# Gated cross attention: attention weights transposed by VectorE and DMA in place of TensorE, query and scores stages moved ahead

### What does this kernel compute?

```python
memory_proj = jnp.einsum('bme,de->bmd', memory, W_mem)
scores = jnp.einsum('bnd,bmd->bnm', hidden_states, memory_proj) / jnp.sqrt(jnp.float32(D))
attn = jax.nn.softmax(scores, axis=-1)
memory_context = jnp.einsum('bnm,bmd->bnd', attn, memory_proj)
gate_input = jnp.concatenate([hidden_states, memory_context], axis=-1)
gate = jax.nn.sigmoid(jnp.einsum('bnf,df->bnd', gate_input, W_gate) + b_gate)
fused = hidden_states + gate * memory_context
return _rmsnorm(fused, norm_w)
```

### Which lines change?

VectorE transposes each 32 by 32 block of the normalised weights in place (`dve.transpose`), into `blocks`. One DMA writes `blocks` to a tensor in memory, four more read it back with the blocks exchanged, into `swapped`; ScalarE and VectorE split `swapped` into `at`. This is done for the weights of groups 1 to 7; group 0 keeps the TensorE transpose (`first_transpose`). On TensorE, in all groups but the first and last, `stage_q` moves between `gate_x` and `gate_a` of slot 0 and `stage_scores` between `gate_x` and `gate_a` of slot 1; the lists of ScalarE and VectorE are rearranged to suit. `wt_raw`, used at the start only, now lies over `blocks` and `swapped`.

```diff
+Q = 32
+QB = P // Q
...
-        wt_raw = sb("wt_raw", [P, EC, D])
...
+        spare = sb("spare", [P, 2, QB, GB, Q])
+        blocks, swapped = spare[:, 0], spare[:, 1]
+        wt_raw = spare[:, :, :, :, :].rearrange("p a i b n -> p a (i b n)")
...
+        blocks_dram = nc.dram_tensor("blocks_dram", (QB, Q, QB, GB, Q), F32, kind="Internal").ap()
...
+            def swap_blocks(g):
+                sp.wait_ge(blocks_done, g)
+                sp.dma_start(blocks_dram.rearrange("i m j b n -> (i m) j b n"), blocks[:, :, :, :]).then_inc(blocks_out, 16)
+                sp.wait_ge(blocks_out, 16 * g)
+                for j in range(QB):
+                    sp.dma_start(swapped[j * Q:(j + 1) * Q],
+                                 blocks_dram[:, :, j].rearrange("i m b n -> m i b n")).then_inc(ld_swapped, 16)
...
                 store(g, 0)
+                if left > 1:
+                    swap_blocks(g + 1)
...
             def split_at(g):
-                act.wait_ge(t_made, g + 1)
-                hi(at[:, :, 0, :], ps_t[:, :].rearrange("p (b s) -> p b s", b=GB)).then_inc(at_hi_done, 1)
+                act.wait_ge(ld_swapped, QB * 16 * g)
+                act.wait_ge(a_made, GB * g)
+                hi(at[:, :, 0, :].rearrange("p b (i n) -> p i b n", i=QB), swapped[:, :, :, :]).then_inc(at_hi_done, 1)
...
+                square(g, 2)
                 if not last:
                     split_at(g + 1)
-                square(g, 2)
                 tanh(g, 3)
...
+            def transpose_blocks(g):
+                dve.wait_ge(attn_done, g + 1)
+                dve.transpose(blocks[:, :, :, :], attn[:, :, :].rearrange("p b (j m) -> p j b m", j=QB)).then_inc(blocks_done, 1)
...
+                    softmax_bias(g + 1)
+                    finish(g, 0, stores=False)
+                    normalise(g + 1)
+                    dve.wait_ge(wt_lo_done, 1)
+                    transpose_blocks(g + 1)
                 else:
                     finish(g - 1, GB - 2, stores=not second)
+                    if not last:
+                        split_mt(g + 1)
                     finish(g - 1, GB - 1, stores=not second)
+                    if not last:
+                        split_q(g + 1)
+                    add_bias(g, 0)
+                    weigh(g, 0)
+                    fuse(g, 0, p, loads)
+                    if split:
+                        split_xt(g + 2, p, 0)
+                    if not last:
+                        softmax_bias(g + 1)
+                    add_bias(g, 1)
+                    finish(g, 0)
+                    if not last:
+                        normalise(g + 1)
+                        transpose_blocks(g + 1)
+                    weigh(g, 1)
+                    fuse(g, 1, p, loads)
...
             def slots(g, p, first=False, last=False):
                 for b in range(GB):
-                    if b == 3 and not last:
-                        gate_x(g, p, b, range(DC // 2))
-                        stage_transpose(g + 1)
-                        gate_x(g, p, b, range(DC // 2, DC))
-                    elif not (first and b < 2):
+                    if not (first and b < 2):
                         gate_x(g, p, b)
+                    if not (first or last):
+                        if b == 0:
+                            stage_q(g + 1, 1 - p)
+                        elif b == 1:
+                            stage_scores(g + 1)
                     gate_a(g, b)
                     context(g, b, free=not (first and b < 2))
-                    if not last:
+                    if first:
                         if b == 0:
-                            stage_q(g + 1, 1 - p, first=first)
+                            stage_q(g + 1, 1 - p, first=True)
                         elif b == 1:
                             stage_scores(g + 1)
-                        elif b == 3:
-                            pe.wait_ge(m_lo_done, g + 1)
-                            stage_a(g + 1)
+                if not last:
+                    pe.wait_ge(m_lo_done, g + 1)
+                    stage_a(g + 1)
```

More of the change, by code:

```diff
@@ L135, in gated_cross_attention @@
         inv_done, attn_done = sem("inv_done"), sem("attn_done")
+        blocks_done, blocks_out, ld_swapped = sem("blocks_done"), sem("blocks_out"), sem("ld_swapped")
         z_done, tanh_done, u_done, fused_done = sem("z_done"), sem("tanh_done"), sem("u_done"), sem("fused_done")
@@ L287, in softmax, with split_first_at @@
                 last.then_inc(exp_done, 1)
+            def split_first_at():
+                act.wait_ge(t_made, 1)
+                hi(at[:, :, 0, :], ps_t[:, :].rearrange("p (b s) -> p b s", b=GB)).then_inc(at_hi_done, 1)
             def split_at(g):
-                act.wait_ge(t_made, g + 1)
-                hi(at[:, :, 0, :], ps_t[:, :].rearrange("p (b s) -> p b s", b=GB)).then_inc(at_hi_done, 1)
+                act.wait_ge(ld_swapped, QB * 16 * g)
+                act.wait_ge(a_made, GB * g)
+                hi(at[:, :, 0, :].rearrange("p b (i n) -> p i b n", i=QB), swapped[:, :, :, :]).then_inc(at_hi_done, 1)
             def split_a(g):
@@ L316, in slots @@
                     square(g - 1, GB - 1)
-                tanh(g, 0)
+                if first:
+                    tanh(g, 0)
                 if not last:
@@ L322, in slots @@
                     split_q(g + 1)
+                if not first:
+                    tanh(g, 0)
                 square(g, 0)
@@ L325, in slots @@
                     split_xt(g + 2, p, 0, loads[1])
-                tanh(g, 1)
+                if first:
+                    tanh(g, 1)
                 if not last:
                     softmax(g + 1)
+                if not first:
+                    tanh(g, 1)
                 if split:
@@ L361, in _ @@
             hi(wt_hi[:, :, :], wt_raw[:, :, :]).then_inc(wt_hi_done, 1)
-            split_at(0)
+            split_first_at()
             for k in range(EC):
@@ L423, in normalise, with split_first_at @@
                                   inv_sum[:, :].unsqueeze(2).to_broadcast([P, GB, M]), ALU.mult).then_inc(attn_done, 1)
+            def transpose_blocks(g):
+                dve.wait_ge(attn_done, g + 1)
+                dve.transpose(blocks[:, :, :, :], attn[:, :, :].rearrange("p b (j m) -> p j b m", j=QB)).then_inc(blocks_done, 1)
+            def split_first_at():
+                dve.wait_ge(at_hi_done, 1)
+                lo(at[:, :, 1, :], ps_t[:, :].rearrange("p (b s) -> p b s", b=GB), at[:, :, 0, :]).then_inc(at_lo_done, 1)
             def split_at(g):
                 dve.wait_ge(at_hi_done, g + 1)
-                lo(at[:, :, 1, :], ps_t[:, :].rearrange("p (b s) -> p b s", b=GB), at[:, :, 0, :]).then_inc(at_lo_done, 1)
+                lo(at[:, :, 1, :].rearrange("p b (i n) -> p i b n", i=QB), swapped[:, :, :, :],
+                   at[:, :, 0, :].rearrange("p b (i n) -> p i b n", i=QB)).then_inc(at_lo_done, 1)
             def sum_a(g, b):
@@ L472, in slots @@
                         sum_a(g, b)
-                    if b == 0 and not first:
-                        fuse(g - 1, GB - 1, 1 - p, before)
+                    if b == 0 and not (first or last):
+                        split_xt(g + 1, 1 - p, GB - 1)
                     if b:
                         split_a(g, b - 1)
-                    if b == 1 and not (first or last):
-                        split_xt(g + 1, 1 - p, GB - 1)
+                    if b == 1 and not first:
+                        fuse(g - 1, GB - 1, 1 - p, before)
                 if first:
@@ L481, in slots @@
                     dve.wait_ge(ld_gain, 16)
+                    add_bias(g, 0, reuse=False)
+                    weigh(g, 0)
+                    fuse(g, 0, p, loads)
+                    split_mt(g + 1)
+                    split_q(g + 1)
+                    add_bias(g, 1, reuse=False)
+                    split_xt(g + 2, p, 0)
[6 more added lines that the diff above has]
+                    transpose_blocks(g + 1)
                 else:
                     finish(g - 1, GB - 2, stores=not second)
-                add_bias(g, 0, reuse=not first)
-                if not first:
+                    if not last:
+                        split_mt(g + 1)
                     finish(g - 1, GB - 1, stores=not second)
-                weigh(g, 0)
-                fuse(g, 0, p, loads)
-                if not last:
[L490 to L504, removed]
+                    if not last:
+                        split_q(g + 1)
+                    add_bias(g, 0)
+                    weigh(g, 0)
+                    fuse(g, 0, p, loads)
+                    if split:
+                        split_xt(g + 2, p, 0)
+                    if not last:
[5 more added lines that the diff above has]
+                        transpose_blocks(g + 1)
+                    weigh(g, 1)
+                    fuse(g, 1, p, loads)
                 if split:
@@ L512, in slots @@
                 finish(g, 1, stores=not first)
```

(30 more changed lines are left out.)

### What did one profiled run look like?

The page is one execution under the profiler, slowest core; times in us unless marked ns, Lnnn a source line. Parts: engine busy times, 40 slices in busy tenths (PEclk is TensorE's granted clock), DMA queues, the critical chain, the costliest instruction groups (busy, mean ns, idle before and its releaser), DMA issues.

```text
span 276.3 us, 3781 instructions
## 1 busy us (share of the span) xinstructions
PE 265.9 (96%) x1284; PEld 221.0 (80%) x1284; DVE 204.8 (74%) x339; ACT 121.9 (44%) x280; POOL 37.9 (14%) x78
## 2 busy tenths in 40 slices
PE   8889999999999999999999999999999999999990
PEld 3577888888888888888888888888888888888880
DVE  2598959898498957989298965989298964868344
ACT  4567544634364442734355351734245431534221
POOL 1032801201111110101101100111102011111211
PEclk9979999999999999999999999999999999999999
DMA  5999760405613082313713083123503060112012
GB/s 163 308 412 413 300 229 4 151 2 205 253 38 114 38 337 83 106 47 136 324 38 114 0 324 132 51 101 97 206 17 135 2 228 0 42 38 76 24 52 76
DMA packets 13501, 37.39 MB, mean 135 GB/s; under 512 B 1328, under 2 KB 4144, under 8 KB 11568
## 3 DMA queue, kind: packets, MB, share of 16 engines
q1 hardware_dynamic: 13488, 37.23, 36.5%
HBM read 28.84 MB, written 8.39 MB: 135 GB/s over the span
## 4 chain that ended last, share of the span: by engine, by line
PE 92%; DMA 2%; SPq 2%; DVE 1%; ACT 1%; issue 0%; DVEq 0%; POOL 0%; ACTq 0%; POOLq 0%
PE ps_gate L560 16%; PE ps_gate L561 16%; PE ps_gate L562 16%; PE ps_ctx L560 6%; PE ps_ctx L562 6%; PE ps_ctx L561 6%; PE ps L566 6%; PE ps L567 6%; PE ps L561 5%; PE ps L560 5%; PE ps L562 5%; DMA mt_raw<-mem_t_dram 2%; PE ps L603 1%; SPq L188 1%; SPq L187 1%; DVE mt L382 0%
## 5 line engine op out<-in xcount | busy, mean ns | idle before, releaser
L560 PE MATMUL ps_gate<-wx_hi,xt_hi 128*128 128x512 f32 x128 | 50.7, 396 | 0.0
L561 PE MATMUL ps_gate<-wx_lo,xt_hi 128*128 128x512 f32 x128 | 50.0, 391 | 0.0
L562 PE MATMUL ps_gate<-wx_hi,xt_lo 128*128 128x512 f32 x128 | 49.9, 390 | 0.0
L442 DVE TENSOR_TENSOR row<-ps_gate,bias 128x512 f32<-128x512 f32 x32 | 22.1, 690 | 32.7 <-PE ps_gate L562 32.3
L307 ACT ACTIVATE row<-row 128x512 f32<-128x512 f32 x32 | 20.3, 633 | 55.3 <-DVE row L442 54.8
L245 POOL TENSOR_TENSOR safe_sq<-mean_sq,eps 128x1 f32<-128x1 f32 x32 | 9.2, 288 | 210.0 <-ACT squares L301 210.0
L562 PEld LDWEIGHTS ps_gate<-wx_hi,xt_lo 128*128 128x128 f32 x128 | 24.0, 188 | 5.2
L560 PEld LDWEIGHTS ps_gate<-wx_hi,xt_hi 128*128 128x128 f32 x128 | 24.1, 188 | 4.4
L561 PEld LDWEIGHTS ps_gate<-wx_lo,xt_hi 128*128 128x128 f32 x128 | 24.1, 188 | 4.2
L449 DVE SCALAR_TENSOR_TENSOR row<-row,ps_ctx 128x512 f32<-128x512 f32 x32 | 21.9, 686 | 5.4 <-ACT row L307 4.2
L560 PE MATMUL ps<-xt_hi,w_hi 128*128 128x512 f32 x64 | 25.2, 394 | 0.7 <-DVE xt_lo L382 0.7
(11 more groups left out here) (71 smaller groups left out, 524.2 us busy)
## 6 DMA issues: line engine op xcount, KB each, us to landing
x_rows<-x_dram SPq DMA_DIRECT2D x8, 1024.0 KB, 4.9
out_dram<-result SPq DMA_DIRECT2D x31, 256.0 KB, 2.1
xt_raw<-x_t_dram SPq DMA_DIRECT2D x7, 1024.0 KB, 7.2
mt_raw<-mem_t_dram SPq DMA_DIRECT2D x8, 512.0 KB, 6.7
m_raw<-mem_dram SPq DMA_DIRECT2D x8, 512.0 KB, 3.4
xt_raw<-x_t_dram SPq DMA_DIRECT2D x4, 256.0 KB, 3.8
result<-w_gate_t_dram SPq DMA_DIRECT2D x4, 256.0 KB, 6.7
wx_raw<-w_gate_t_dram SPq DMA_DIRECT2D x4, 256.0 KB, 7.5
```

The costliest lines, as they stand in the source:

```text
L442: dve.tensor_tensor(row[:, b % 2], ps_gate[b % 2][:, :], bias[:, :], ALU.add).then_inc(z_done, 1)
L560: pe.matmul(dst, left[0], right[0], start=first, stop=False)
L561: pe.matmul(dst, left[0], right[1], start=False, stop=False)
L562: return pe.matmul(dst, left[1], right[0], start=False, stop=end)
```

### How long did it take before?

| what | value |
|---|---|
| time, median of 3 executions | 277.1 us (275.48 to 277.15) |
| the profiled execution's own time | 278.05 us |
| its span in the profile | 276.3 us |
| mean granted TensorE clock | 0.992 |
| ScalarE busy | 121.9 us (44%) |
| VectorE busy | 204.8 us (74%) |
| DMA queue q1, share of 16 engines | 36.5% |

### What did the forecast say?

TensorE was taken to bound the kernel; removing the transposes gave 274.0 us, and the first group's 0.9 us wait plus a little queueing made 275.2 us. The range was 273.3 to 281.5 us.

### What happened to the run time?

New time over old: 0.9897, so faster.

| | before | changed |
|---|---|---|
| median of 12 runs each | 276.51 us (275.42 to 277.68) | 273.32 us (272.78 to 275.16) |
| profiled execution | 278.05 us | 273.32 us |
| its span | 276.3 us | 271.5 us |

The ratio is 0.9897, with a 95% interval of 0.9876 to 0.9917: 1.03% faster, 2.85 us of 276.5, between 2.3 and 3.4 us. The plain difference of the two medians is 3.19 us, inside the same interval.

What follows compares the result with a forecast made beforehand.

Steps and rivals of the forecast that it cites:

- only what leaves TensorE's queue, or makes it wait, counts: Whole kernel: TensorE, busy 96% of the span, bounds it from end to end, so work elsewhere costs nothing unless TensorE waits.
- The gain per group: TensorE in groups 1 to 7: four transposes (0.35 us) and a slower matmul behind them, 0.44 us a group, 3.1 in seven.
- The path through VectorE and memory: From normalised weights to `stage_a`: transpose, two splits, write, read and hops, 7.8 us; first group has 6.9, short by 0.9.
- The leg through memory: In the new path: a 256 KB write, taken as a store's 2.1 us, and a read of the same, 2.1 us.
- queueing behind the first group's loads: First group's transfers: a little time added to the sum for loads ahead of them, 0.3 us.
- The other six groups: Their scores come 12 matmuls earlier, leaving 9.6 us: 1.8 us to spare, less about 0.7 of other VectorE work.
- The end of the sum: Whole kernel: 274.0 us plus the first group's 0.9 and a little for queueing, 275.2 us.
- the likeliest outcome: Whole kernel: a time within 1%, chance 0.44, against 0.30 for faster and 0.26 for slower by over 1%.
- The way to a slower kernel: Memory legs of 3.6 us instead of 2.1: first group waits 3.9 us, other six about 1.9 each, ending at 289 us.

### Why was the prediction right or wrong?

The main cause of the outcome is that TensorE's queue bounds the kernel and the change takes four transposes out of it in seven groups: 31.58 us from one group's `stage_a` to the next became 31.08. (`stage_a` is the step that reads the transposed weights.) With the transposes left out and nothing put in their place the kernel before went from 277.2 to 273.0 us, ratio 0.9854, and its trace is 3.46 us shorter between first and last `stage_a`. The changed kernel, at ratio 0.9897, keeps 2.49 us of the 3.46; the other 0.97 us are a wait of 0.90 us in the first of the seven groups and 0.07 us of slower matmuls behind it.

- That only what leaves TensorE's queue, or makes it wait, counts was right. VectorE's busy time went up by 3.7 us and the transfers by 3.7 MB, at no cost beyond that one wait.
- The gain per group was forecast as 0.44 us, 3.1 us in seven. It measured 0.49 and 3.46. The step read the transposes (0.35 us) and one matmul behind them (0.09), and left out the slightly slower pitch of about ten that follow (0.05). This is the first term that was mis-sized.
- The path through VectorE and memory was forecast at 7.8 us from the normalised weights, with 6.9 available in the first group: short by 0.9. The trace has 7.67 us from the normalised weights to the matmul that reads the result (7.5 to the end of the last pass, the split that writes the low part), 6.77 available, and so 0.90 lost. The leg through memory, priced by the 2.1 us of a store, took 2.0 each way. The Trainium skill, "VectorE: DVE Perf Modes", section "The three transpose paths", says that VectorE's transpose gives a grid of separately transposed 32 by 32 blocks and not one of 128 by 128. The changed kernel is built on that: its transposing pass took 0.71 us and five transfers exchange the blocks; no run here tries a larger one.
- The 0.3 us added for queueing behind the first group's loads had no row behind it, and is the second term that was mis-sized: it measured nothing. In the first group the reads could be issued 1.98 us after the write, as in the second (2.00). With the query and scores stages put back where they were all seven groups waited, not the first alone, so room in TensorE's order decides it, not the start's loads.
- The other six groups were forecast with about 1.1 us to spare; they have 1.39, and wait for nothing. That room is bought by moving the query and scores stages ahead: with the stages put back and the new path kept, each of them took about 1.54 us more and the kernel 284.1 us, ratio 1.025. With the stages moved and TensorE's transpose kept it took 277.4 us, ratio 1.0002. So neither half of the change gains alone; together they gain.
- The end of the sum was 1.9 us faster, 0.7%, and the likeliest outcome was given as within 1%. The measured 1.03% lies just on the other side, and its interval (0.8 to 1.2%) holds both. What failed is the sum's size: 0.35 us too little for the transposes and 0.3 us too much for queueing, with the mechanism right. These two make 0.65 us, and the trace's 2.49 us is 0.6 above the 1.9; the last 0.4 us up to the ratio's 2.85 are inside its interval, without a cause shown. The time itself, 275.2 us, was also built on 277.1 us for the kernel before, the median of 3 executions, where that of 12 is 276.51: 0.6 of the 1.9 us between it and the measured 273.32 come from there. The measured time lies at the very edge of the range, whose lower end was 273.3.
- The way to a slower kernel, transfers of 3.6 us a leg, didn't occur: they took 1.8 to 2.4 us. When the write was done twice, 2.0 us more on the path, the kernel ended at 278.8 us, ratio 1.0037. The first group lost 1.9 us more by its wait and the next stretch 1.5 us by a granted clock of 0.50 (1.2 GHz) over 3 us, while the other groups together lost only about 0.7 us.

### What carries over to other kernels?

Where TensorE bounds a kernel, the price of a small step in its queue is the difference of two periods, with and without it, and includes the matmuls behind it. A transpose can be taken off it at no cost only where the room between maker and reader, counted in matmuls of other work times their pitch, is longer than the whole path; here the path takes about 12 us from the scores, 48 matmuls gave 10.9 us and every group waited, and 60 gave 13.6 and none did. Count that room for the first group by itself, and look at what the last engine of the path does just ahead: its own list, not the DMA, can be what ends last.

### What did the runs show of the hardware?

- A wait of 2.8 us on TensorE cost 1.5 us more behind it, with the granted clock at 0.50 for about 3 us; waits of 1.5 us, once in each of six groups, left the clock at 1.00 behind them and cost only themselves and 0.07 us.
- Seven writes of 256 KB and 28 reads of 64 KB in 512-byte pieces, the reads issued in fours 0.43 us apart, landed 1.8 to 2.4 us after their issue, 2.0 at the median, as fast as a plain store of 256 KB (2.1).
- Start stretches of the same code differed by up to 2.1 us between profiles, almost as much as the effect in question; the period of a group that waits for nothing repeated to 0.01 us.
